# Expert loops written out, with one gather and one adding scatter issued in turn

## The diff under test

The loops of `experts` are written out for every half, with constants in place of loop registers. The index columns are used where they lie, without the copies into `from_now` and `to_now`. The buffers of gathered rows, weights and results are four halves deep, and the down product has two PSUM banks. GpSimd gathers three halves, then alternates: one gather of half m+3, one scatter of half m. TensorE transposes the rows of half m+1 behind the first chunk of half m, and spreads the down product of half m-1 over the later chunks of half m. VectorE weighs half m-2 behind the first chunk of half m.

```diff
-    LG = HALVES
-    SLOTS = 2 * HALVES
...
+    LEAD = 3
+    NR = 4
...
-        from_now = sb("from_now", [P, 2, n_t], I32)
-        to_now = sb("to_now", [P, 2, nh], I32)
-        weight = sb("weight", [P, 2, n_t])
-        rows = sb("rows", [P, 2, n_t, row])
+        weight = sb("weight", [P, NR, nh])
+        rows = sb("rows", [P, NR, nh, row])
...
-        res = sb("res", [P, 2, nh, D])
+        res = sb("res", [P, NR, nh, D])
...
-        ps_d = a.ps(f"{name}_ps_d", [P, 512])
...
+        ps_d = a.ps(f"{name}_ps_d", [P, 2, 512])
...
             @block.gpsimd
             def _(pool):
-                        if k % HALVES == 0 and ok(e := 2 * i + k // HALVES, n_exp):
-                            par = (k // HALVES) % 2
-                            if not isinstance(e, int) or e >= 2:
-                                pool.wait_ge(rowsT_made, HALVES * (e - 1))
-                                pool.wait_ge(weight_done, e - 1)
-                                pool.wait_ge(gathered[par], 16 * n_t * (i + k // HALVES // 2))
-                            pool.sem_inc(started, 1)
-                            nc.gpsimd.tensor_copy(from_now[:, par, :], blk(index, e)).then_inc(from_done, 1)
-                            pool.wait_ge(from_done, e + 1)
-                            pool.sem_inc(started, 1)
-                            for t in range(n_t):
-                                nc.gpsimd.indirect_dma_start(
-                                    out=rows[:, par, t, :], out_offset=None, in_=table,
-                                    in_offset=bass.IndirectOffsetOnAxis(ap=from_now[:, par, t:t + 1], axis=0),
-                                    bounds_check=n_rows - 1, oob_is_err=True).then_inc(gathered[par], 16)
...
+                def gather(m, t):
+                    e, hh, q = m // HALVES, m % HALVES, m % NR
+                    if t == 0 and m >= NR:
+                        pool.wait_ge(rowsT_made, m - NR + 1)
+                        pool.wait_ge(weight_done, m - NR + 1)
+                    at = hh * nh + t
+                    nc.gpsimd.indirect_dma_start(
+                        out=rows[:, q, t, :], out_offset=None, in_=table,
+                        in_offset=bass.IndirectOffsetOnAxis(ap=index[:, e, at:at + 1], axis=0),
+                        bounds_check=n_rows - 1, oob_is_err=True).then_inc(gathered[q], 16)
+                def scatter(m, t):
+                    e, hh, q = m // HALVES, m % HALVES, m % NR
+                    if t == 0 and hh == 0:
+                        for before in range(max(m - HALVES, 0), m):
+                            pool.wait_ge(added[before % NR], landed(before))
+                    if t == 0:
+                        pool.wait_ge(res_done, m + 1)
+                    at = hh * nh + t
+                    nc.gpsimd.indirect_dma_start(
+                        out=acc, out_offset=bass.IndirectOffsetOnAxis(ap=index[:, e, at:at + 1], axis=0),
+                        in_=res[:, q, t, :], in_offset=None, compute_op=ALU.add,
+                        bounds_check=last_row, oob_is_err=last_row == n_rows - 1).then_inc(added[q], 16)
+                for m in range(LEAD):
+                    for t in range(nh):
+                        gather(m, t)
+                for m in range(N):
+                    for t in range(nh):
+                        if m + LEAD < N:
+                            gather(m + LEAD, t)
+                        scatter(m, t)
+                for m in range(N - NR, N):
+                    pool.wait_ge(added[m % NR], landed(m))
...
             @block.scalar
...
+                cut_in(0)
+                cut_rows(0)
+                for m in range(N):
+                    for ch in range(CK + 1):
+                        if gated and ch < CK:
+                            act.wait_ge(gu_made, CK * m + ch + 1)
+                            if CK * m + ch >= 2:
+                                act.wait_ge(hid_done, CK * m + ch - 1)
+                            nc.scalar.activation(act_g[:, ch % 2, :], ps_g[:, ch % 2, 0:n_col], ACT.Gelu).then_inc(act_done, 1)
+                        part = ch - 1 if gated else ch
+                        if 0 <= part < CK:
+                            cut_hidden(m, part)
+                        if ch == 1 and m + 1 < N:
+                            cut_rows(m + 1)
+                    if m % HALVES == 0 and m // HALVES + 1 < n_exp:
+                        cut_in(m // HALVES + 1)
...
             @block.vector
...
+                def weigh(m):
+                    q = m % NR
+                    dve.wait_ge(weight_done, m + 1)
+                    dve.wait_ge(down_made, m + 1)
+                    if m >= NR:
+                        dve.wait_ge(added[q], landed(m - NR))
+                    by = weight[:, q, :].rearrange("p (t d) -> p t d", d=1).to_broadcast([P, nh, D])
+                    nc.vector.tensor_tensor(res[:, q], ps_d[:, m % 2, 0:n_col].rearrange("p (t d) -> p t d", t=nh),
+                                            by, ALU.mult).then_inc(res_done, 1)
...
+                for m in range(N + 2):
+                    for ch in range(CK + 1):
+                        if m < N:
+                            if gated and ch < CK:
+                                dve.wait_ge(act_done, CK * m + ch + 1)
+                                if CK * m + ch >= 2:
+                                    dve.wait_ge(hid_lo_done, CK * m + ch - 1)
+                                nc.vector.tensor_tensor(hid[:, ch % 2, :], act_g[:, ch % 2, :], ps_u[:, ch % 2, 0:n_col],
+                                                        ALU.mult).then_inc(hid_done, 1)
+                            if ch >= 1:
+                                cut_hidden(m, ch - 1)
+                        if ch == 0 and m >= 2:
+                            weigh(m - 2)
+                        if ch == 1 and m + 1 < N:
+                            cut_rows(m + 1)
+                    if m % HALVES == 0 and m // HALVES + 1 < n_exp:
+                        cut_in(m // HALVES + 1)
...
             @block.tensor
...
+                def turn(m):
+                    q = m % NR
+                    pe.wait_ge(gathered[q], landed(m))
+                    if m >= 1:
+                        pe.wait_ge(rows_lo_done, m)
+                    for t in range(nh):
+                        ins = nc.tensor.transpose(ps_t[:, t * P:(t + 1) * P], rows[:, q, t, 0:D], c.ident[:])
+                    ins.then_inc(rowsT_made, 1)
...
+                turn(0)
+                for m in range(N + 1):
+                    for ch in range(CK):
+                        if m < N:
+                            first(m, ch)
+                        if ch == 0 and m + 1 < N:
+                            turn(m + 1)
+                        if m >= 1:
+                            for t in range(nh):
+                                if t == ch - 1 or (ch == CK - 1 and t >= ch):
+                                    second(m - 1, t)
```

More of the change, by code:

```diff
@@ L1486, in _, with experts @@
                 sp.wait_ge(loaded, 32)
-def experts(nc, c, name, dram_w, *, n_exp, n_t, gated, index, table, row, acc):
+def experts(nc, c, name, dram_w, *, n_exp, n_t, gated, index, table, row, acc, last_row):
     F = 512
@@ L1500, in experts @@
     N = n_exp * HALVES
-    LG = HALVES
-    SLOTS = 2 * HALVES
-    n_bodies = -(-(N + LG + 1) // SLOTS)
-    last = N // SLOTS
+    LEAD = 3
+    NR = 4
     n_rows = table.shape[0]
[L1507 to L1512, removed]
     with ExitStack() as stack:
@@ L1534, in experts @@
         ps_u = a.ps(f"{name}_ps_u", [P, 2, 512]) if gated else None
-        ps_d = a.ps(f"{name}_ps_d", [P, 512])
-        started = sem("started")
-        from_done = sem("from_done")
-        to_done = sem("to_done")
+        ps_d = a.ps(f"{name}_ps_d", [P, 2, 512])
         weight_done = sem("weight_done")
-        gathered = [sem("gathered0"), sem("gathered1")]
+        gathered = [sem(f"gathered{q}") for q in range(NR)]
         weights_in = [sem("weights_in0"), sem("weights_in1")]
@@ L1550, in experts @@
         res_done = sem("res_done")
-        added = [sem("added0"), sem("added1")]
+        added = [sem(f"added{q}") for q in range(NR)]
         left = hid_done if gated else hid_lo_done
+        landed = lambda m: 16 * nh * (m // NR + 1)
         with nc.Block() as block:
@@ L1557, in _ @@
             def _(sp):
-                def load(e, par):
-                    for n, src in enumerate(dram_w[:-1]):
[L1560 to L1571, removed]
+                for e in range(n_exp):
+                    par = e % 2
+                    if e >= 2:
+                        sp.wait_ge(in_cut_lo, e - 1)
+                        sp.wait_ge(out_cut_lo, e - 1)
+                    for n, src in enumerate(dram_w[:-1]):
+                        sp.dma_start(w_in[:, par, n], src[e]).then_inc(weights_in[par], 16)
```

(233 more changed lines are left out.)

## The computation

```python
# layer 0 (16 experts)
scores = jax.nn.softmax(logits, axis=-1).T
topk_weight, topk_idx = jax.lax.top_k(scores, C)
xg = flat_x[topk_idx]
g = jnp.einsum('ecd,eid->eci', xg, Wg)
u = jnp.einsum('ecd,eid->eci', xg, Wu)
h = jax.nn.gelu(g, approximate=False) * u
eo = jnp.einsum('eci,edi->ecd', h, Wd)
eo = eo * topk_weight[..., None]
flat_out = jnp.zeros_like(flat_x).at[topk_idx.reshape(-1)].add(eo.reshape(-1, d))
# layer 1 (8 experts)
expert_in = jnp.einsum('gtec,gth->egch', dispatch, x)
h = jax.nn.relu(jnp.einsum('egch,ehf->egcf', expert_in, wi))
expert_out = jnp.einsum('egcf,efh->egch', h, wo)
y = jnp.einsum('gtec,egch->gth', combine, expert_out)
```

## Where the time went without the edit

| | before |
|---|---|
| median of 3 runs (lowest to highest) | 2478.3 us (2471.37 to 2496.45) |
| profiled execution: time, span | 2473.97 us, 2472.1 us |
| PE busy | 1828.6 us (74%) |
| DVE busy | 1379.5 us (56%) |
| POOL busy | 1156.6 us (47%) |
| ACT busy | 1129.0 us (46%) |
| granted TensorE clock, mean | 0.821 |
| first experts call, 934 to 1415 us: PE, DVE, ACT, POOL busy | 294.55, 228.51, 180.37, 329.67 us |

### One profiled run, no edit

How to read it: one execution, slowest core, us unless ns; L and a number is a source line. 1 busy time by engine, 2 the same in 40 slices (tenths; PEclk the granted TensorE clock), 3 DMA queues, 4 the chain that set the end, 5 groups by cost and what they waited for, 6 DMA issues and landing times. The chain is left out here.

```text
span 2472.1 us, 74360 instructions
## 1 busy us (share of the span) xinstructions
PE 1828.6 (74%) x30382; PEld 1240.9 (50%) x30382; DVE 1379.5 (56%) x3139; ACT 1129.0 (46%) x1614; POOL 1156.6 (47%) x1113
## 2 busy tenths in 40 slices
PE   5888889999679395666666616999989999966452
PEld 2555566666567293444434412555555555546331
DVE  3677665454567774545444424777774444426931
ACT  2677677575234003333333302666666666621021
POOL 4445454352236103777777733777774333212033
PEclk9999999695579656888888855999999999955566
DMA  5444444343211002333333233333333343323033
GB/s 163 136 139 146 140 143 129 111 147 93 76 33 51 17 2 76 63 62 62 62 61 62 37 49 120 112 122 123 122 123 115 114 120 115 113 88 99 5 78 94
DMA packets 224427, 230.10 MB, mean 93 GB/s; under 512 B 60176, under 2 KB 170569, under 8 KB 224073
## 3 DMA queue, kind: packets, MB, share of 16 engines
q1 hardware_dynamic: 198792, 205.87, 27.5%
q0 software_dynamic: 25344, 20.01, 6.1%
HBM read 147.24 MB, written 82.75 MB: 93 GB/s over the span
## 5 line engine op out<-in xcount | busy, mean ns | idle before, releaser
L478 DVE TENSOR_REDUCE A_row_max<-A_ps_ring 128x8 bf16<-128x1024 f32 (+1 forms) x512 | 516.8, 1009 | 318.3 <-PE A_ps_ring L564 314.2
L379 ACT ACTIVATE A_probs<-A_ps_ring 128x1024 f32<-128x1024 f32 (+1 forms) x512 | 524.7, 1025 | 314.8 <-PE A_ps_ring L643 311.5
L661 PE MATMUL A_ps_o<-A_probs,A_v_ones 128*32 128x128 f32 (+1 forms) x8192 | 355.1, 295 | 16.8 <-POOL A_probs L366 15.4
L1612 POOL DMA_INDIRECT acc<-M_experts_res,M_experts_to_now x144 | 231.1, 1605 | 133.5 <-issue 81.0
L661 PEld LDWEIGHTS A_ps_o<-A_probs,A_v_ones 128*32 128x32 f32 (+1 forms) x8192 | 205.3, 114 | 78.7 <-POOL A_probs L366 18.0
L579 PE MATMUL A_ps_ring<-A_q_parts,A_k_parts 32*128 32x128 f16 x4096 | 217.5, 227 | 0.0
L643 PE MATMUL A_ps_ring<-A_max_rows,sel 32*128 32x128 bf16 x4096 | 213.1, 225 | 0.0
L564 PE MATMUL A_ps_ring<-A_k_parts,A_q_parts 32*128 32x128 f16 (+1 forms) x4096 | 193.2, 214 | 25.1 <-ACT A_probs L379 18.0
L564 PEld LDWEIGHTS A_ps_ring<-A_k_parts,A_q_parts 32*128 32x128 f16 x4096 | 114.4, 96 | 155.2 <-issue 131.9
L1590 POOL DMA_INDIRECT M_experts_rows<-table,M_experts_from_now x144 | 155.4, 1079 | 60.6 <-issue 39.3
L1764 PE MATMUL M_experts_ps_t<-ident,M_experts_rows 128*128 128x128 f32 x144 | 31.7, 353 | 193.1 <-DMA M_experts_rows<-table,M_experts_from_now 193.1
(11 more groups left out here) (232 smaller groups left out, 4210.9 us busy)
## 6 DMA issues: line engine op xcount, KB each, us to landing
A_q_parts<-parts_q SPq DMA_DIRECT2D x128, 256.0 KB, 3.2
parts_q<-A_q_both SPq DMA_DIRECT2D x64, 256.0 KB, 2.2
A_k_parts<-parts_k SPq DMA_DIRECT2D x64, 256.0 KB, 3.2
numerators<-A_raw SPq DMA_DIRECT2D x64, 256.0 KB
A_outT<-numerators SPq DMA_DIRECT2D x64, 256.0 KB, 3.2
A_outT<-reciprocals SPq DMA_DIRECT2D x64, 256.0 KB, 3.3
A_k_parts<-parts_k SPq DMA_DIRECT2D x64, 154.0 KB, 2.7
parts_k<-A_k_both SPq DMA_DIRECT2D x32, 256.0 KB, 3.0
```

Source lines behind the costliest of these rows:

```text
L379: nc.scalar.activation(probs[0:nk, n % 4, :], ring[0:nk, (2 * s) % 3].rearrange("p j n -> p (j n)"), ACT.Exp, scale=scale).then_inc(exp_do ...
L478: nc.vector.tensor_reduce(row_max[:, b % 2, 2 * half:2 * half + 2, 0:4], ring[:, (2 * s + 1) % 3, :, 0:4 * nk].rearrange("p j (g k) -> p j ...
L661: ins = mm(ps_o[32 * g:32 * g + VW, j * P:(j + 1) * P], v_ones[0:nk, q % 3, r, 4 * j + g, :], probs[0:nk, n % 4, (4 * jj + g) * P:(4 * jj ...
L1612: nc.gpsimd.indirect_dma_start(out=acc, out_offset=bass.IndirectOffsetOnAxis(ap=to_now[:, off % 2, t:t + 1], axis=0), in_=res[:, off % 2, ...
```

## Timing with the edit

| | before | after |
|---|---|---|
| median, 4 runs each (lowest to highest) | 2484.16 us (2471.37 to 2496.45) | 2787.58 us (2776.87 to 2798.04) |
| profiled execution: time, span | 2473.97 us, 2472.1 us | 2798.04 us, 2796.3 us |
| first call of `experts`, first gather's start to last scatter's end | 504.6 us | 799.1 us |
| second call, likewise | 87.0 us | 101.5 us |
| granted TensorE clock in the first call | 0.82 | 0.71 |

What follows compares the result with a forecast made beforehand. It took a loop of GpSimd and TensorE, turning once each half, as the bound: its terms made 26 us against 15.0, on 29 halves +320 us, plus some 10 us in the second call; 2810 us, range 2680 to 2900.

Steps and rivals of the forecast that it cites:

- GpSimd sets the pace, and 12.7 us a half would be its own limit: Experts stage: GpSimd's two streams set the pace; if only GpSimd counted, a half would fall from 15.0 to 12.7 us.
- The weighing of half m stands behind the first chunk of half m+2, whose gathers stand behind scatters of half m-1: GpSimd, VectorE and TensorE: the new order closes a loop, so GpSimd and TensorE take turns each half, 26 us against 15.0.
- TensorE must first finish the iteration it interrupted: TensorE reaches the first chunk of half m+2 only after the iteration it interrupted for transposes; transposes and products 11.5 us.
- The terms of one turn: Five successive pieces of one half's loop through GpSimd, TensorE and the weighing, 26 us a half in all.
- Scatters and gathers: On GpSimd, three scatters and three gathers per half: 3 x 1.87 + 3 x 1.31 = 9.5 us.
- landing of the last rows: From the end of the half's last gather on GpSimd to TensorE's transposes: 1.8 us.
- transposes and products: TensorE's transposes and one half's products, 6.3 + 5.7 us, less a little, clock at half rate at first: 11.5 us.
- Gelu to weighing: Gelu (0.60 us), product and weighing behind TensorE's work: about 2.4 us a half.
- start of the scatter: GpSimd's scatter starts after the weighing: about 1 us, with 2.53 us seen there at worst.
- +320 us in the first call, +10 us in the second: Experts calls: 26 us a half against 15.0, on 29 halves, +320 us; the second, shorter call loses some 10 us more.
- The clock falls again in each stall: TensorE: the stall again leaves the clock at half rate at first, within 11.5 us for transposes and one half's products.
- a clock kept high: TensorE's clock not falling in the stalls would make it 22.5 us a half, and about 2700 us in all.

## Looking back

### Why the prediction held, and where it was off

The prediction was 2810 us, range 2680 to 2900; 2787.58 us was measured. Main cause: the changed order closes a loop between GpSimd and TensorE that turns once for each half of an expert, 25.6 us a turn on average, where the kernel before needed 15.4 us a half. The first expert call grew from 504.6 to 799.1 us. Running the gathers four halves ahead instead of three, one constant, took the kernel from 2787.58 to 2407.68 us, below the 2480.62 us of the kernel before on the same chip.

- *GpSimd sets the pace, and 12.7 us a half would be its own limit.* Nearly: with the gathers four halves ahead it took 13.95 us a half on average. Eight DMA issues make 13.05 us of that (1.36 us a gather, 1.90 us a scatter, a little longer in turn than in groups); in the rest are waits for adds to land, about 1 us in one expert, and issues that took longer (a gather up to 1.96 us).
- *The weighing of half m stands behind the first chunk of half m+2, whose gathers stand behind scatters of half m-1.* That is what the trace shows from 960 to 1735 us: 30 waits of TensorE for rows (442.7 us) and 30 of GpSimd for the weighing (388.3 us), alternating. It was told from other causes on the chip: issuing four gathers and then four scatters gave 2436.17 us with every other engine's stream unchanged; moving the transposes to the end of TensorE's iteration and the weighing ahead of them gave 2406.22 us, in one run, with GpSimd's stream unchanged.
- *TensorE must first finish the iteration it interrupted.* With the transposes alone moved to the end of the iteration, a half took 19.5 us on average and the kernel 2568.87 us, in one run: that term left the loop, and the loop stayed.
- *The terms of one turn.* Scatters and gathers 9.5 us forecast, 9.47 us measured; landing of the last rows 1.8 and 1.71; transposes and products 11.5 and 11.28; Gelu to weighing 2.4 and 1.91; start of the scatter 1 and 0.90. Together 26 us forecast (the terms as listed add up to 26.2), 25.27 us measured in the turn that starts at 1322.14 us. In every second turn Gelu to weighing took longer, 2.63 us in one, as VectorE cut the next expert's weights first; so no term was far off. The 2.53 us taken as the worst start of a scatter was GpSimd's whole idle time there; the scatter started 2.30 us behind the weighing.
- *+320 us in the first call, +10 us in the second.* Measured in the profiles: +294.5 and +14.5 us. The sum took 26 us a half instead of 25.58, and for before 15.0 us a half, from one expert in the middle, instead of the mean of 15.42: over 29 halves each is worth 12 us, and together they make nearly all of the difference. The second call's loop (13.3 us a half, from one first scatter at 2708.29 us to the next at 2721.61 us) had not been worked out, only allowed for. Another 14.5 us lay ahead of the first gather, in code that was not touched, and were not forecast; that start moved by 31 us among the profiles, so part of how close the total came may be chance.
- *The clock falls again in each stall.* In the turn from 1322.14 us TensorE stood still 15.38 us ahead of the transposes; then the granted clock was 0.50 in its first 4.58 us of work and 0.97 in its last 6.00 us. Over the first call it was 0.71, against 0.82 before and 0.84 with the gathers four halves ahead. What a clock kept high would give within the loop was not tried.

Two places of the Trainium skill bear on this. "Perfetto Trace Analysis", section "Optimization Strategy", says that a gap repeating on the engine that should be saturated can mean too few buffers for the next tile. Here GpSimd's gap of some 13 us in every half looked like that, but the same four buffers without it (gathers four halves ahead, 2407.68 us) show that the order was at fault, not their number. "DMA: Bandwidth & Descriptors", section "Anatomy of one DMA", says that a DMA's semaphore wait is held on the issuing sequencer, not in the DMA engines. The trace agrees: the scatter that waited until 1322.14 us held back a gather that waited for nothing else, which started 1.89 us behind it, at 1324.03 us.

### What to carry to other kernels

When two kinds of work share one in-order queue, write down for each wait which later item of the same queue it depends on, through every engine, and count how many iterations one turn of that loop spans: the period is at least the turn divided by that number. A lead of three (gathers three halves ahead) counted in buffers was a lead of one here, because the consumer ran two halves late and TensorE asked for the next rows ahead of finishing the half at hand. If both engines show a wait of the same count, one for each iteration, and neither is full, look for such a loop before looking at the cost of the work.

### What the runs showed of the hardware

Changing between gathers and scatters costs a little. Where four gathers and then four scatters were issued, the first scatter behind gathers was busy 1.62 us and the fourth 1.55 us; the first gather behind scatters took 1.09 us, where the shortest of the run took 1.006 us. In turn, nearly every one pays: 1.59 us and 1.06 us. Gaps included, eight issues in turn take 13.05 us; in groups they come to 12.85 us (7.52 us for the scatters, 1.40 us for the first gather and 1.31 us for each further one), if no gather takes longer than that. By this estimate the change costs 0.2 us a half, some 6 us over 32 halves. The totals do not show it: in the first call GpSimd was busy 348.2 us in groups, and 347.8 us in turn with the gathers four halves ahead. In both runs single gathers took up to 1.94 and 1.96 us; what lengthened them is open.
